# Attention scores from two float32r parts in both halves of the TensorE array, and row maxima of two key blocks read in one instruction

## The chip, the cores and the metric

The kernel runs on one core of a Trainium2 chip. The metric is the device time of one execution in microseconds (us). All times of the profile are of one profiled execution.

## The reference

Two transformer layers over `x` of 2 x 2048 tokens with 256 channels. The first has linear attention and a mixture of 8 experts; the second has full softmax attention and a key-value memory. The change touches the second layer's attention (16 heads of 16 channels), of which the reference reads:

```
qkv = (x @ Wqkv).reshape(b, l, 3, H, DH)
q, k, v = (qkv[:, :, 0], qkv[:, :, 1], qkv[:, :, 2])
q = q * cos + rotate_half(q) * sin
k = k * cos + rotate_half(k) * sin
scores = jnp.einsum('bqhd,bkhd->bhqk', q, k) * DH ** (-0.5)
attn = jax.nn.softmax(scores, axis=-1)
out = jnp.einsum('bhqk,bkhd->bqhd', attn, v).reshape(b, l, d) @ Wo
```

## The kernel before, in words

Each engine runs a program written out by hand; semaphores join them. Two stages matter here.

`stage_project` goes over 8 groups of 512 tokens. It computes q, k and v, rotates q and k, turns them so that channels lie on partitions (`T_ps`), and splits each into three bf16 parts whose sum is the float32 value: the high part on ScalarE (`high`), the remainder on VectorE (`remainders`), the middle part on ScalarE (`middle`), the low part on GpSimd (`lesser`). SyncE stores the parts in `qk_dram`.

`stage_attention` takes 32 heads (2 sequences of 16), each with 2048 queries and keys. A head's q and k stand in SBUF as six blocks of 16 rows (`Q_BLOCKS`, `K_BLOCKS`: the six products of parts that count), so that one bf16 matmul over 96 rows gives a score. Each score is computed twice. The first time, queries lie on partitions: for a tile `m` of 128 queries, four matmuls (`maximum`, one for each block `kb` of 512 keys) write into three banks of `mx_ps` in the order 0, 1, 0, 2, and VectorE takes the maximum of each bank (`maxima`, L1516). When a head's 16 tiles are through, the negated maxima are split into three bf16 parts on GpSimd, turned by one matmul (`turn_maxima`, L1624), and copied by DMA as three more rows of q, against rows of ones in k. The second time, keys lie on partitions: four matmuls (`scores`) over 99 rows for a tile `kt` of 128 keys write `sT_ps`; ScalarE takes the exponential in two halves (L1567); `weigh` multiplies by v and a block of ones, as four float32 matmuls in the four column groups of the array (L1616).

The loop over `kt` (16 turns a head, unrolled for four heads) does both at once: the maxima run 22 tiles ahead (one head and `LEAD` = 6 tiles), so there are 22 tiles of maxima before the loop, 490 turns with all the work, and 22 turns without maxima. TensorE runs its matmuls in program order. In one turn that is: `maximum` 0, `scores` 0 and 1 (of the next turn), `maximum` 1, `scores` 2, `maximum` 2, `scores` 3, `maximum` 3, `weigh`. `maximum` 2 writes the bank that `maximum` 0 wrote, so it waits until VectorE has read it:

```
pe.wait_ge(mx_read, t + 3 if BANK[kb] == 0 else t + 1)
```

A head's q and k are loaded two heads ahead by SyncE, on which the copies of the maxima's rows and the stores of the outputs stand too.

Of the kernel before, what the change touches and what calls it, by code (L numbers as in the profile page):

```python
# [16 lines left out]
BF16 = mybir.dt.bfloat16  # L17
# [60 lines left out]
def setup(nc, ctx, io):  # L78
# [9 lines left out]
    k.identb = sb("identb", [P, P], BF16)  # L88
# [10 lines left out]
def stage_modulation(k):  # L99
    nc, io = k.nc, k.io  # L100
    with ExitStack() as ctx:
# [17 lines left out]
        with nc.Block() as block:  # L119
# [37 lines left out]
            def _(dve):  # L157
# [18 lines left out]
                nc.vector.tensor_copy(k.identb[:], k.ident[:])  # L176
# [867 lines left out]
PARTS = 3  # L1044


def stage_project(k):
    nc, io = k.nc, k.io
    with ExitStack() as ctx:
# [16 lines left out]
        rest = sb("c_rest", [P, 2 * DC, GT])  # L1066
        upd = sb("c_upd", [P, G, D])
        parts = sb("c_parts", [P, 2 * DC, PARTS, GT], BF16)
# [11 lines left out]
        hi_ready, rest_ready, mid_ready, low_ready, parts_out = sem("c_hi"), sem("c_rest"), sem("c_mid"), sem("c_low"), sem("c_po")  # L1080

        with nc.Block() as block:
            @block.sync
            def _(sp):
# [6 lines left out]
                with sp.Fori(0, NG) as g:  # L1091
                    for c in range(2 * DC):
                        sp.wait_ge(low_ready, (g + 1) * 2 * DC + c + 1)
                        sp.dma_start(k.qk_dram[c, :, :, bass.ts(g, GT)].rearrange("a p n -> p a n"), parts[:, c]).then_inc(parts_out, 16)
# [3 lines left out]
            def _(pool):  # L1098
# [8 lines left out]
                def lesser(g):  # L1107

                    for c in range(2 * DC):
                        pool.wait_ge(mid_ready, g * 2 * DC + c + 1)  # L1110
                        nc.gpsimd.tensor_tensor(parts[:, c, 2, :], rest[:, c, :], parts[:, c, 1, :], ALU.subtract).then_inc(low_ready, 1)

                gather(0, 0)
                gather(0, 1)
                with pool.Fori(0, NG // 2 - 1) as i:
                    for u in range(2):
                        gather(i + 1, u)
                        lesser(i * 2 + u)
                lesser(NG - 2)
                lesser(NG - 1)  # L1120

            @block.vector
            def _(dve):
# [63 lines left out]
                def remainders(g):  # L1187

                    dve.wait_ge(T_done, (g + 1) * G)
                    for c in range(2 * DC):  # L1190
                        dve.wait_ge(hi_ready, g * 2 * DC + c + 1)

                        dve.wait_ge(low_ready, g * 2 * DC + c + 1)
                        V.scalar_tensor_tensor(rest[:, c, :], T_ps[:, c, :], 0.25 if c < DC else 1.0, parts[:, c, 0, :],
                                               ALU.mult, ALU.subtract).then_inc(rest_ready, 1)
# [35 lines left out]
            def _(act):  # L1231
# [27 lines left out]
                def middle(g):  # L1259

                    for c in range(2 * DC):
                        act.wait_ge(rest_ready, g * 2 * DC + c + 1)
                        nc.scalar.copy(parts[:, c, 1, :], rest[:, c, :]).then_inc(mid_ready, 1)

                def group(i, u, ahead):
# [12 lines left out]
                    middle(g)  # L1278
# [11 lines left out]
            def _(pe):  # L1290
# [3 lines left out]
                pe.nop().then_inc(low_ready, 2 * DC)  # L1294
# [25 lines left out]
                def group(g, ahead):  # L1320
                    pe.wait_ge(hT_ready, g + 1)
                    project(g, 0)
                    if not (isinstance(g, int) and g == 0):

                        pe.wait_ge(rest_ready, g * 2 * DC)
# [23 lines left out]
Q_BLOCKS = (0, 1, 2, 0, 1, 0)  # L1349
K_BLOCKS = (0, 0, 0, 1, 1, 2)  # L1350
Q_LOADS = ((0, 0, 3), (3, 0, 2), (5, 0, 1))
K_LOADS = tuple((n, part, 1) for n, part in enumerate(K_BLOCKS))
# [17 lines left out]
def stage_attention(k):  # L1370
    nc = k.nc
    ROWS = len(Q_BLOCKS) * DH
# [4 lines left out]
    BANK = (0, 1, 0, 2)  # L1377
    TURN = KT - LEAD + 2
    STORED = 16 * QB
    LOADS_PER = len(Q_LOADS) + len(K_LOADS)  # L1380
    with ExitStack() as ctx:
        sb, psum, sem = scratch(k, ctx)
        q = sb("t_q", [P, SLOTS, S], BF16)
        kk = sb("t_k", [P, SLOTS, S], BF16)
        v = sb("t_v", [P, SLOTS, KT, VW])
        probs = sb("t_p", [P, 2, S])
        peak = sb("t_peak", [P, 2, KT, QB])
        top = sb("t_top", [P, 2, KT])
# [8 lines left out]
        nT_ps = mx_ps[0:PARTS * KT, 2, 0:P]  # L1397

        qk_in = [sem(f"t_in{u}") for u in range(SLOTS)]
        ones_ready, v_ready, wo_in, wo_ready = sem("t_ones"), sem("t_vr"), sem("t_woi"), sem("t_wor")  # L1400
        mx_done, mx_read, top_ready, neg_steps, neg_ready = sem("t_mxd"), sem("t_mxr"), sem("t_top"), sem("t_ns"), sem("t_nr")
        nT_done, nT_ready, row_in = sem("t_nTd"), sem("t_nTr"), sem("t_row")
# [16 lines left out]
        with nc.Block() as block:  # L1419
            @block.sync  # L1420
            def _(sp):
                def load(n, u):

                    b, hd = n // H, n % H
                    for t, which, blocks in ((q, 0, Q_LOADS), (kk, 1, K_LOADS)):
                        src = k.qk_dram[bass.ds(which * DC + hd // HC, 1), :, bass.ds((hd % HC) * DH, DH), bass.ds(b * S, S)]
                        for at, part, count in blocks:
                            sp.dma_start(t[at * DH:(at + count) * DH, u, :],
                                         src[:, part:part + count].rearrange("o a d n -> (o a) d n")).then_inc(qk_in[u], 16)

                sp.nop().then_inc(o_out, STORED)
                load(0, 0)
                load(1, 1)
                sp.dma_start(wo[:], k.io["L1_Wo"].rearrange("(c p) n -> p c n", p=P)).then_inc(wo_in, 16)

                def rows(n, u):

                    sp.wait_ge(nT_ready, n + 1)
                    sp.dma_start(q[ROWS:ROWS + PARTS, u, :].rearrange("a (t n) -> a t n", n=P), negT[:]).then_inc(row_in, 16)
# [26 lines left out]
            def _(pool):  # L1466
                for u in range(SLOTS):
                    nc.gpsimd.memset(kk[ROWS:ROWS + PARTS, u, :], 1.0).then_inc(ones_ready, 1)
                pool.wait_ge(ones_ready, SLOTS)
                nc.gpsimd.memset(v[:, :, :, DH:], 1.0).then_inc(ones_ready, 1)  # L1470
# [5 lines left out]
                def split(n, u):  # L1476

                    wait_alone(pool, top_ready, n + 1)
                    w = u % 2
                    g = nc.gpsimd  # L1480
                    g.tensor_scalar_mul(neg[:, 0], top[:, w], -1.0).then_inc(neg_steps, 1)  # L1481

                    pool.wait_ge(nT_done, n + 1)
# [199 lines left out]

# [486 lines left out]
```

## Time and profile before

| | |
|---|---|
| median of 3 runs | 3071.86 us (3066.33 to 3074.3) |
| profiled execution, span | 3072.1 us |
| TensorE matmuls busy in it | 2701.2 us (88%) |
| VectorE busy | 2153.1 us (70%) |
| ScalarE busy | 1411.8 us (46%) |
| the 490 full turns of the attention loop | about 1147 to 2621 us of the span |

The profile gives no time of the profiled execution but its span; that stands 0.2 us from the median. Matmuls are pipelined: one's duration in the trace is longer than the distance to the next one's start, so distances between starts are what tells the cost.

### The profile page before, as it was taken

Reading aid. Unit: us, or ns where it says so; the run is one execution under the profiler, and the core shown is the slowest. Engines: PE = TensorE matmul, PEld = TensorE weight load, DVE = VectorE, ACT = ScalarE, POOL = GpSimd, SP = SyncE. Lnnn points to the kernel's source line nnn. Section 1 sums busy time; section 2 is a strip of 40 time slices with the busy share of each in tenths; the row PEclk is TensorE's granted clock in tenths of the full one; section 3 lists DMA queues with packets and bytes.
Section 4 is the critical chain, followed back from the end, with each engine's and each line's share of the span. In section 5 each row is a group of like instructions: output and inputs, shape, how many; then the busy total and the mean of one; then the engine's idle time right before and its main releaser. Section 6 shows DMA issues by size and latency. Waiting matters only on the chain. (4 is left out here: it accounts for less than half of the span.)

```text
span 3072.1 us, 46023 instructions
## 1 busy us (share of the span) xinstructions
PE 2701.2 (88%) x12398; PEld 1159.6 (38%) x12399; DVE 2153.1 (70%) x5116; ACT 1411.8 (46%) x1880; POOL 544.1 (18%) x658
## 2 busy tenths in 40 slices
PE   6967799999756569999999999999999999778876
PEld 3556655555433302222222222222222222245554
DVE  4657522222278678888888888888888888288886
ACT  1113011111123206666666666666666666745552
POOL 0022211111245300000000000000000000057775
PEclk8965599999978859999999999999999999988988
DMA  4145111111223210001000010000100000157766
GB/s 165 68 152 184 48 41 42 41 43 43 80 77 111 81 31 15 26 18 29 16 28 26 18 29 15 29 20 24 29 15 29 17 26 18 35 162 241 220 211 177
DMA packets 118273, 206.05 MB, mean 67 GB/s; under 512 B 22966, under 2 KB 73782, under 8 KB 117850
## 3 DMA queue, kind: packets, MB, share of 16 engines
q1 hardware_dynamic: 80682, 109.34, 11.1%
q0 software_dynamic: 27056, 85.09, 9.5%
q10 hardware_dynamic: 10368, 9.44, 0.9%
q8 instruction: 99, 1.62, 0.2%
q14 instruction: 68, 0.56, 0.1%
HBM read 156.21 MB, written 47.21 MB: 66 GB/s over the span
## 5 line engine op out<-in xcount | busy, mean ns | idle before, releaser
L1516 DVE TENSOR_REDUCE t_peak<-t_mx_ps 128x1 f32<-128x512 f32 x2048 | 1301.3, 685 | 247.7 <-PE t_mx_ps L1596 240.2
L1567 ACT ACTIVATE t_p<-t_sT_ps 128x1024 f32<-128x1024 f32 x1024 | 996.6, 1021 | 571.7 <-PE t_sT_ps L1604 569.6
L1596 PE MATMUL t_mx_ps<-t_k,t_q 96*128 96x512 bf16 x2048 | 803.8, 397 | 58.8 <-DMA t_k<-qk_dram 27.0
L1604 PE MATMUL t_sT_ps<-t_q,t_k 99*128 99x512 bf16 x2048 | 695.3, 383 | 0.6 <-ACT t_p L1567 0.2
L1616 PE MATMUL t_pv_ps<-t_p,t_v 128*32 128x512 f32 x4096 | 550.2, 609 | 0.6 <-ACT t_p L1567 0.6
L1596 PEld LDWEIGHTS t_mx_ps<-t_k,t_q 96*128 96x128 bf16 x2048 | 195.5, 97 | 809.4 <-DVE t_peak L1516 626.5
L1780 POOL DMA_INDIRECT p_Y<-in_L_table_dram,p_sl x256 | 257.8, 1007 | 170.7 <-DVE p_sl L1865 93.7
L1604 PEld LDWEIGHTS t_sT_ps<-t_q,t_k 99*128 99x128 bf16 x2048 | 198.9, 99 | 145.3 <-ACT t_p L1567 25.8
L1019 DVE TENSOR_TENSOR e_fuse<-e_u_ps,e_silu 128x512 f32<-128x512 f32 x72 | 49.8, 691 | 236.7 <-PE e_u_ps L952 236.7
L1481 POOL TENSOR_SCALAR t_neg<-t_top 128x16 f32<-128x16 f32 x32 | 8.1, 254 | 1010.1 <-DVE t_top L1519 1010.1
L1616 PEld LDWEIGHTS t_pv_ps<-t_p,t_v 128*32 128x32 f32 x4096 | 80.9, 108 | 221.4 <-issue 187.1
L2045 PE MATMUL p_out_ps<-p_Y,p_diag 128*128 128x256 f32 x512 | 135.7, 425 | 31.5 <-ACT p_diag L1972 31.4
L952 PE MATMUL e_g_ps<-wg,e_xT 128*128 x288 | 144.3, 624 | 12.4 <-DVE e_xT L1014 12.3
L929 POOL DMA_INDIRECT e_x<-h_dram,e_sl x73 | 69.2, 947 | 387.8 <-DVE e_sl L1027 387.8
L961 PE MATMUL e_y_ps<-wd,e_fuseT 128*128 x576 | 136.2, 379 | 0.9 <-DVE e_fuseT L1023 0.9
L952 PE MATMUL e_u_ps<-wu,e_xT 128*128 x288 | 136.2, 596 | 0.0
L2045 PEld LDWEIGHTS p_out_ps<-p_Y,p_diag 128*128 128x128 f32 x512 | 109.2, 216 | 67.0 <-ACT p_diag L1972 40.4
L2035 PE MATMUL p_sim_ps<-wsim,p_hT 128*128 128x512 f32 x256 | 119.2, 611 | 11.7 <-ACT p_hT L1956 6.9
L961 PEld LDWEIGHTS e_y_ps<-wd,e_fuseT 128*128 128x128 f32 x576 | 109.4, 190 | 46.2 <-issue 35.1
L989 ACT ACTIVATE e_silu<-e_g_ps 128x512 f32<-128x512 f32 x72 | 43.0, 597 | 177.8 <-PE e_g_ps L952 177.8
L995 ACT COPY e_y<-e_y_ps 128x256 f32<-128x256 f32 x72 | 26.9, 374 | 210.9 <-PE e_y_ps L961 210.9
L1312 PE MATMUL c_qk_ps<-c_wqkv,c_hT 128*128 128x512 f32 x128 | 78.6, 746 | 50.2 <-DVE c_rot L1184 49.0
(217 smaller groups left out, 2537.4 us busy)
## 6 DMA issues: line engine op xcount, KB each, us to landing
qk_dram<-c_parts SPq DMA_DIRECT2D x32, 384.0 KB, 2.4
t_k<-qk_dram SPq DMA_DIRECT2D x192, 64.0 KB
ys_dram<-e_y ACTq DMA_DIRECT2D x72, 128.0 KB, 1.7
od_dram<-t_o SPq DMA_DIRECT2D x128, 64.0 KB
od<-od_dram SPq DMA_DIRECT2D x16, 512.0 KB, 6.8
t_q<-qk_dram SPq DMA_DIRECT2D x32, 192.0 KB
x_res<-in_L_attn_x_dram SPq DMA_DIRECT2D x1, 4096.0 KB, 20.9
h_dram<-a_h SPq DMA_DIRECT2D x8, 512.0 KB, 2.8
```

The costliest lines, as they stand in the source:

```text
L929: nc.gpsimd.indirect_dma_start(X[:], None, k.h2_dram, bass.IndirectOffsetOnAxis(ap=sl[:, 0:1], axis=0)).then_inc(x_in, 16)
L952: mm = nc.tensor.matmul(ps[:], XT[:, c, :], w[:, bass.ds(e, 1), c, :], start=(c == 0), stop=(c == DC - 1))
L961: mm = nc.tensor.matmul(y_ps[:, 0:D], fuseT[:, c, :], k.wd[:, bass.ds(e, 1), c, :], start=(c == 0), stop=(c == FC - 1))
L1312: mm = nc.tensor.matmul(qk_ps[:], hT[:, c, s * P:(s + 1) * P], wqkv[:, c, 0:2 * D], start=(c == 0), stop=(c == DC - 1))
L1516: nc.vector.reduce_max(peak[:, w, m, kb:kb + 1], mx_ps[:, BANK[kb], :], AX.X).then_inc(mx_read, 1)
L1567: nc.scalar.activation(probs[:, kt % 2, hf * 1024:(hf + 1) * 1024].rearrange("p (j n) -> p j n", n=512), sT_ps[:, hf], ACT.Exp).then_inc(e ...
L1596: nc.tensor.matmul(mx_ps[:, BANK[kb], :], q[0:ROWS, u, m * P:(m + 1) * P], kk[0:ROWS, u, kb * 512:(kb + 1) * 512], start=True, stop=True). ...
L1604: mm = nc.tensor.matmul(sT_ps[:, hf, j, :], kk[0:ROWS + PARTS, u, kt * P:(kt + 1) * P], q[0:ROWS + PARTS, u, qb * 512:(qb + 1) * 512], sta ...
L1616: mm = nc.tensor.matmul(pv_ps[j * VW:(j + 1) * VW, :], v[:, u, kt, :], probs[:, kt % 2, j * 512:(j + 1) * 512], start=(kt == 0), stop=(kt ...
L1780: nc.gpsimd.indirect_dma_start(Y[:, u, j, :], None, io["L1_table"], bass.IndirectOffsetOnAxis(ap=sl[:, u, j:j + 1], axis=0)).then_inc(y_in ...
L2035: mm = nc.tensor.matmul(sim_ps[:, u % 2, n * 512:(n + 1) * 512], hT[:, c, u * P:(u + 1) * P], k.wsim[:, c, n * 512:(n + 1) * 512], start=( ...
L2045: mm = nc.tensor.matmul(out_ps[:, 0:D], diag[:, v % 2, j, :], Y[:, v, j, D:], start=(j == 0), stop=(j == PH - 1))
```

## The change

The parts become two, in float32r (a float32 whose mantissa is cut), so three blocks of 16 rows replace six, and 48 rows fit into half of the array's rows. q, k and the rows of maxima are loaded twice, at partitions 0 and 64 (`HALVES`). Matmuls that follow one another alternate between the halves. The middle part on ScalarE and the low part on GpSimd go; VectorE writes the second part. `maximum` 0 and 1 stand ahead of `scores` 0, write two neighbouring banks, and VectorE reads both in one instruction of 1024 elements. The last `maximum` of a tile (3, where it was 2) writes a bank that is free only when that first read is over. The maxima are negated in VectorE's last reduction, turned as float32 ahead of `maximum` 3, and split by VectorE in two instructions; GpSimd's five go.

```
-PARTS = 3
+PARTS = 2
...
-        parts = sb("c_parts", [P, 2 * DC, PARTS, GT], BF16)
+        parts = sb("c_parts", [P, 2 * DC, PARTS, GT], F32R)
...
-                        V.scalar_tensor_tensor(rest[:, c, :], T_ps[:, c, :], 0.25 if c < DC else 1.0, parts[:, c, 0, :],
-                                               ALU.mult, ALU.subtract).then_inc(rest_ready, 1)
+                        V.scalar_tensor_tensor(parts[:, c, 1, :], T_ps[:, c, :], 0.25 if c < DC else 1.0, parts[:, c, 0, :].bitcast(F32),
+                                               ALU.mult, ALU.subtract).then_inc(low_ready, 1)
...
-Q_LOADS = ((0, 0, 3), (3, 0, 2), (5, 0, 1))
-K_LOADS = tuple((n, part, 1) for n, part in enumerate(K_BLOCKS))
+Q_LOADS = ((0, 0, 2), (2, 0, 1))
+K_LOADS = ((0, 0, 1), (1, 0, 2))
+BLOCKS = 3
+HALVES = (0, 64)
...
-    BANK = (0, 1, 0, 2)
-    TURN = KT - LEAD + 2
+    READS = 3
+
+    BANKS = (((0, 1), (2,), (0,)), ((1, 2), (0,), (2,)))
+    TURN = KT - LEAD
...
+                for u in range(2):
+                    sp.wait_ge(ones_ready, 2 * (u + 1))
+                    load(u, u)
...
                 for u in range(SLOTS):
-                    nc.gpsimd.memset(kk[ROWS:ROWS + PARTS, u, :], 1.0).then_inc(ones_ready, 1)
+                    for half in HALVES:
+                        nc.gpsimd.memset(kk[half + 32:half + 64, u, :].bitcast(F32), 1.0).then_inc(ones_ready, 1)
...
+                    for r in reads:
+                        banks = BANKS[m % 2][r]
+                        dve.wait_ge(mx_done, (n * KT + m) * READS + r + 1)
+                        nc.vector.reduce_max(peak[:, w, m, r:r + 1], mx_ps[:, banks[0]:banks[-1] + 1, :].rearrange("p b n -> p (b n)"),
+                                             AX.X).then_inc(mx_read, 1)
...
                 def maximum(n, u, m, kb):
...
+                    r = max(kb - 1, 0)
+                    half, bank = HALVES[kb % 2 if kb < 2 else 0], BANKS[m % 2][r][kb if kb < 2 else 0]
+                    if kb != 1:
+                        pe.wait_ge(mx_read, (n * KT + m) * READS + r + 1)
+                    mm = nc.tensor.matmul(mx_ps[:, bank, :], q[half:half + ROWS, u, m * P:(m + 1) * P],
+                                          kk[half:half + ROWS, u, kb * 512:(kb + 1) * 512], start=True, stop=True)
...
+                    half = HALVES[0 if qb == 0 else 1]
...
                         peak_at(0)
-                        next_scores(0, 1)
                         peak_at(1)
+                        next_scores(0)
+                        next_scores(1)
+                        peak_at(2)
                         next_scores(2)
-                        peak_at(2)
+                        if kt == TURN and ahead >= 1:
+                            turn_maxima(n + 1, (u + 1) % 2, (n + 2) * KT * READS + (1 if ahead >= 2 else 0))
+                        peak_at(3)
                         next_scores(3)
-                        if kt == TURN + 1 and ahead >= 2:
-
-                            pe.wait_ge(nT_ready, n + 2)
-                        peak_at(3)
                         weigh(n, u, kt)
```

TensorE's program in one turn, before; `t_mx_ps` rows are `maximum`, `t_sT_ps` rows `scores`, `t_pv_ps` rows `weigh`, and the name in brackets is the semaphore waited for:

```order
L1596 MATMUL t_mx_ps<-t_k,t_q 128x512 [waits t_mxr]
L1603 ISA
L1604 MATMUL t_sT_ps<-t_q,t_k 128x512 [waits t_e]
L1604 MATMUL t_sT_ps<-t_q,t_k 128x512
L1595 REGISTER_ALU
L1596 MATMUL t_mx_ps<-t_k,t_q 128x512 [waits t_mxr]
L1603 REGISTER_ALU
L1604 MATMUL t_sT_ps<-t_q,t_k 128x512 [waits t_e]
L1595 REGISTER_ALU
L1596 MATMUL t_mx_ps<-t_k,t_q 128x512 [waits t_mxr]
L1604 MATMUL t_sT_ps<-t_q,t_k 128x512
```

The turn goes on with the fourth `maximum` and then `weigh`. The same turn in the changed kernel, from its second score on:

```order
L1579 MATMUL t_sT_ps<-t_q,t_k 128x512
L1567 REGISTER_ALU
L1568 MATMUL t_mx_ps<-t_k,t_q 128x512 [waits t_mxr]
L1578 REGISTER_ALU
L1579 MATMUL t_sT_ps<-t_q,t_k 128x512 [waits t_e]
L1567 REGISTER_ALU
L1568 MATMUL t_mx_ps<-t_k,t_q 128x512 [waits t_mxr]
L1579 MATMUL t_sT_ps<-t_q,t_k 128x512
L1586 REGISTER_ALU
L1591 MATMUL t_pv_ps<-t_p,t_v 32x512 [waits t_e]
L1591 MATMUL t_pv_ps<-t_p,t_v 32x512 x3
```

Ahead of these stand two `maximum` rows, of which the second has no wait, and the first score. The matmul that waits for the read of its own tile's first bank is now followed by one score and then `weigh`; before, it was followed by a score and a `maximum`.

VectorE's program from the start of the attention stage to its loop (all 16 tiles of the first head, 6 of the second), before and then changed:

```order
L1516 TENSOR_REDUCE t_peak<-t_mx_ps 128x1 [waits t_mxd] x64
L1519 TENSOR_REDUCE t_top<-t_peak 128x16 [waits t_mxr]
L1516 TENSOR_REDUCE t_peak<-t_mx_ps 128x1 [waits t_mxd] x9
L1525 CAST t_negT<-t_mx_ps 48x128 [waits t_row,t_nTd]
L1516 TENSOR_REDUCE t_peak<-t_mx_ps 128x1 [waits t_mxd] x15
```

Changed:

```order
L1485 TENSOR_REDUCE t_peak<-t_mx_ps 128x1 [waits t_mxd] x48
L1489 TENSOR_REDUCE t_neg<-t_peak 128x16 [waits t_mxr]
L1485 TENSOR_REDUCE t_peak<-t_mx_ps 128x1 [waits t_mxd] x2
L1496 CAST t_negT<-t_mx_ps 16x128 [waits t_nTd]
L1498 TENSOR_TENSOR t_negT<-t_mx_ps,t_negT 16x128 [waits t_nTh]
L1485 TENSOR_REDUCE t_peak<-t_mx_ps 128x1 [waits t_mxd] x16
```

A tile has three reads where it had four, and turning a head's maxima costs VectorE two instructions where it cost one.

## Rows read from the trace of the kernel before

**Rows 1.** The page: busy time of each engine, share of the span, instructions.
```profile
PE 2701.2 (88%) x12398; PEld 1159.6 (38%) x12399; DVE 2153.1 (70%) x5116; ACT 1411.8 (46%) x1880; POOL 544.1 (18%) x658
```
**Rows 2.** Busy time by stage: loads, maxima ahead, full turns, turns without maxima.
```profile
core 0: us, PE busy (x) PEld busy (x) DVE busy (x) ACT busy (x) POOL busy (x), PEclk, DMA share, GB/s
870.00:1060.00 190.00, 128.08 (x432) 73.84 (x432) 158.24 (x308) 61.92 (x134) 81.54 (x68) 0.90 0.26 86
1085.20:1147.00 61.80, 45.52 (x90) 6.12 (x91) 55.85 (x89) 0.00 (x0) 1.49 (x6) 0.50 0.06 16
1147.00:2621.00 1474.00, 1456.54 (x7871) 387.04 (x7873) 1254.81 (x2021) 972.71 (x1012) 44.20 (x179) 0.99 0.08 22
2621.00:2668.00 47.00, 45.33 (x269) 8.53 (x262) 2.59 (x6) 42.20 (x45) 1.09 (x5) 1.00 0.09 29
```
**Rows 3.** Timeline of one full turn: start, duration, engine, line, operation, count.
```profile
1503.24 0.10 PEld L1596 LDWEIGHTS t_mx_ps<-t_k,t_q 96*128 96x128 bf16 x1 [0.84 <-DVE t_peak L1516]
1503.24 0.39 PE L1596 MATMUL t_mx_ps<-t_k,t_q 96*128 96x512 bf16 x1
1503.47 0.60 PE L1604 MATMUL t_sT_ps<-t_q,t_k 99*128 99x512 bf16 x2
1503.67 2.54 DVE L1516 TENSOR_REDUCE t_peak<-t_mx_ps 128x1 f32<-128x512 f32 x4 [0.39 <-PE t_mx_ps L1596]
1504.42 0.39 PE L1596 MATMUL t_mx_ps<-t_k,t_q 96*128 96x512 bf16 x1
1504.65 0.38 PE L1604 MATMUL t_sT_ps<-t_q,t_k 99*128 99x512 bf16 x1
1504.87 0.38 PE L1596 MATMUL t_mx_ps<-t_k,t_q 96*128 96x512 bf16 x1
1505.18 1.06 PE L1616 MATMUL t_pv_ps<-t_p,t_v 128*32 128x512 f32 x8
1506.17 0.39 PE L1596 MATMUL t_mx_ps<-t_k,t_q 96*128 96x512 bf16 x1
```
**Rows 4.** VectorE's reductions of one and of two banks: ns min/median/max.
```profile
L1516 DVE TENSOR_REDUCE t_peak<-t_mx_ps x2048: 669/682/693, 1085.9 to 2621.2; 128x1 f32<-128x512 f32 x187
...
L1851 DVE TENSOR_REDUCE p_val<-p_sim_ps x32: 1189/1217/1223, 2700.5 to 3026.8; 128x16 f32<-128x1024 f32 x32
```
**Rows 5.** Weight loads and matmuls, bf16 and float32: ns min/median/max.
```profile
L1596 PEld LDWEIGHTS t_mx_ps<-t_k,t_q x2048: 95/96/152, 1085.2 to 2620.3; 96*128 96x128 bf16 x187
...
L1312 PEld LDWEIGHTS c_qk_ps<-c_wqkv,c_hT x124: 186/190/338, 871.0 to 1054.3; 128*128 128x128 f32 x124
L1312 PE MATMUL c_qk_ps<-c_wqkv,c_hT x124: 592/592/1220, 871.1 to 1054.7; 128*128 128x512 f32 x124
```
**Rows 6.** Timeline: a float32 matmul whose weight load came after a wait.
```profile
951.85 0.70 PE L1312 MATMUL c_qk_ps<-c_wqkv,c_hT 128*128 128x512 f32 x1 [0.70 <-DVE c_rot L1184]
```
**Rows 7.** Timeline of a short window: `weigh`'s four column groups.
```profile
1505.18 0.64 PE L1616 MATMUL t_pv_ps<-t_p,t_v 128*32 128x512 f32 x4
```
**Rows 8.** Timeline between the two stages.
```profile
1060.89 4.49 POOL L1111 TENSOR_TENSOR c_parts<-c_rest,c_parts 128x512 bf16<-128x512 f32 x4 [15.59 <-ACT c_parts L1263]
...
1070.92 7.02 POOL L1468 MEMSET t_k<- 3x2048 bf16 x4 [5.55 <-POOLq L1082]
1071.00 2.05 SPq L1428 DMA_DIRECT2D t_q<-qk_dram  x3
...
1085.25 1.03 PE L1596 MATMUL t_mx_ps<-t_k,t_q 96*128 96x512 bf16 x2 [27.04 <-DMA t_k<-qk_dram]
```
**Rows 9.** Turning a head's maxima: ns min/median/max.
```profile
L1624 PE MATMUL t_mx_ps<-identb,t_negp x32: 216/237/273, 1136.2 to 2628.0; 128*48 128x128 bf16 x32
L1525 DVE CAST t_negT<-t_mx_ps x32: 271/273/284, 1137.6 to 2628.3; 48x128 bf16<-48x128 f32 x32
```
**Rows 10.** Timeline of TensorE at the half clock.
```profile
1152.22 1.93 PE L1616 MATMUL t_pv_ps<-t_p,t_v 128*32 128x512 f32 x8
1154.09 0.61 PE L1596 MATMUL t_mx_ps<-t_k,t_q 96*128 96x512 bf16 x1
```

More of the change, by code:

```diff
@@ L16 @@
 F32 = mybir.dt.float32
-BF16 = mybir.dt.bfloat16
+F32R = mybir.dt.float32r
 I32 = mybir.dt.int32
@@ L1257, in high @@
                         nc.scalar.activation(parts[:, c, 0, :], T_ps[:, c, :], ACT.Copy, scale=0.25 if c < DC else 1.0).then_inc(hi_ready, 1)
[L1259 to L1263, printed above, removed]
                 def group(i, u, ahead):
@@ L1438, in rows @@
                     sp.wait_ge(nT_ready, n + 1)
-                    sp.dma_start(q[ROWS:ROWS + PARTS, u, :].rearrange("a (t n) -> a t n", n=P), negT[:]).then_inc(row_in, 16)
+                    for half in HALVES:
+                        for a in range(PARTS):
+                            sp.dma_start(q[half + ROWS + a:half + ROWS + a + 1, u, :].rearrange("a (t n) -> a t n", n=P).bitcast(F32),
+                                         negT[:, a, :].bitcast(F32)).then_inc(row_in, 16)
                 rows(0, 0)
@@ L1501, in turn @@
                         copy_v(n + 2, (u + 2) % SLOTS)
-                    if ahead >= 1:
-                        split(n + 1, (u + 1) % SLOTS)
                 turns(pool, turn)
@@ L1527, in _ @@
+                def turned(n):
+                    dve.wait_ge(nT_done, n + 1)
+                    if not isinstance(n, int) or n > 0:
+                        dve.wait_ge(row_in, ROW_LOADS * n)
+                    nc.vector.tensor_copy(negT[:, 0, :], nT_ps).then_inc(high_ready, 1)
+                    dve.wait_ge(high_ready, n + 1)
+                    nc.vector.tensor_tensor(negT[:, 1, :], nT_ps, negT[:, 0, :].bitcast(F32), ALU.subtract).then_inc(nT_ready, 1)
                 for m in range(KT):
-                    maxima(0, 0, m, range(QB))
+                    maxima(0, 0, m, range(READS))
@@ L1542, in turn @@
                         if lead:
-                            maxima(*tile, (0,))
-                        if kt == TURN + 1 and ahead >= 1:
+                            maxima(*tile, (0, 1))
+                        if kt == TURN and ahead >= 1:
                             turned(n + 1)
                         if lead:
-                            maxima(*tile, (1, 2, 3))
+                            maxima(*tile, (2,))
                 turns(dve, turn)
```

151 lines of the change are left out of this document (54 added, 97 removed).

## The prediction, made before the changed kernel was run

> **What bounds the kernel now.** I read busy times first. TensorE's matmuls cover 88% of the span [rows 1], but in the table by stage nearly half of the span is the 490 full turns of the attention loop: 1474 us, 3.01 us a turn, with TensorE's matmuls busy for 1456.54 us and VectorE for 1254.81 [rows 2]. Busy matmuls overlap, so that share does not say that TensorE is the bound; the timeline of one turn does. Its marks: the first `maximum` starts at 1503.24, VectorE's first read at 1503.67, the `maximum` that needs the bank of that read at 1504.42, `weigh` at 1505.18, the next turn's first `maximum` at 1506.17 [rows 3]. That is 0.43 + 0.75 + 0.76 + 0.99 = 2.93 us, and it is a chain as much as a queue: a bank is filled (0.43); it is read (0.68 [rows 4]) and the release reaches TensorE (0.07 more); a `maximum`, a score and a `maximum` follow, each some 0.22 after the one before, and 0.10 more passes until `weigh`, whose column groups are another shape of the array, may start; `weigh` takes 0.99. VectorE's four reads take 2.54 and then it waits 0.39. So in the turn as it stands, two things are nearly level: the matmuls one after another, and the chain matmul, read, matmul, `weigh`, which only the 0.76 and the 0.99 share. The rest of the 3.01 us a turn, 38 us over the loop, lies at the edges of heads and of the unrolled loop; I leave it.
>
> **The change, part by part.** Everything is set against the profiled 3072.1 us, which is 0.2 us from the median of the runs, 3071.86.
>
> *The turn.* If only quantities of work counted, it would gain. The first read now takes two banks. The trace has that operation in the last stage: a reduction over two banks of 512, 1211 ns in the mean of its group on the page and 1217 in the median, against 682 for one [rows 4]. VectorE's work falls from 2.54 to 2.54 - 2 x 0.68 + 1.21 = 2.39 us. But the chain is still there and has become longer at its read: `maximum` 3 writes the bank of `maximum` 0, waits for the whole two-bank read, and in TensorE's order `weigh` stands behind it. I rebuild the turn by its four links:
>
> - *Filling.* 0.43 as now, if `maximum` 0 and 1 run side by side. To it I add 0.11: the weights are now four bytes wide. A float32 load of 128 columns takes 190 ns where a bf16 load takes 96 [rows 5]; behind a running matmul both are hidden, but a float32 matmul whose load had to wait lasts 0.70 [rows 6] where it otherwise lasts 0.59 [rows 5], and in this loop the first `maximum`'s load starts only with the matmul itself [rows 3]. The bounds of this term are 0 (load hidden) and 0.11. Link: 0.54.
> - *Reading.* 1.21 + 0.07 = 1.28.
> - *To `weigh`.* `maximum` 3 and score 3 lie in different halves: one distance of 0.22 for both, 0.10 for the change of shape, and again 0.11, because the load of `maximum` 3 is the instruction that waits. Link: 0.43, where three matmuls took 0.76.
> - *`weigh`.* Unchanged, 0.99.
>
> Sum 3.24 us, 0.31 more than 2.93; times 490 it is +152 us. `maximum` 2 and scores 0 to 2 fit into the 1.28 us of the read, and the exponentials keep their slack, so they add nothing.
>
> The Trainium skill (TensorE: Matmul & The Clock Gate, section on weight-path perf modes) says that fast weight load is off for FP32 inputs; the trace agrees for float32 with its 190 against 96 ns, and no row here shows float32r. If float32r loads were as quick as bf16's, the turn by the same links would be 3.02.
>
> Two things in these links are shown by no row. *Do the halves run side by side?* The nearest row is `weigh`: its first four matmuls, one for each column group, all 0.61 to 0.62 long, lie within 0.64 us [rows 7], so four parts of the array do work at once. That is columns, not rows. Bounds: nothing gained (0.22 more in the first link, 0.22 more in the third) and full overlap. I take full overlap. The same page of the Trainium skill (Part 3, packing small matmuls) says that matmuls in distinct row groups run concurrently; with it the sum is 3.24, and without it 3.68. *How fast is a float32r matmul of 512 columns?* Bounds: 0.22, as bf16's [rows 3], and 0.43. The upper one comes from `weigh`: 8 instructions in four groups, so two waves, in about 0.99, or 0.43 a wave with the change of shape off at each end; a float32 product needs two such instructions. I take 0.22, since the change has to make up the cut mantissa with a second part, which it would not if the array did the passes of float32. At 0.43 both links grow by 0.21: 3.66.
>
> *Turning the maxima.* One matmul of 237 ns and one copy of 273 ns a head [rows 9] become a float32 transposition and two VectorE instructions. VectorE has the room (0.8 us idle a turn). The transposition now stands ahead of `maximum` 3, on the chain, and has a shape of its own; I take 0.2 us more a head (0 to 0.5): +6 us. GpSimd's split was not on any path.
>
> *Projection stage.* Eight groups in 190 us [rows 2]. 32 ScalarE and 32 GpSimd instructions go. In the middle of the stage they run beside VectorE's and TensorE's exchange; at its end they do not: GpSimd's last four run until 1065.4, of which about 4 us come after VectorE's last remainder [rows 8]. I take -8 us in all (-15 to 0).
>
> *Into the attention stage.* Loads began at 1071.00 and the first `maximum` at 1085.25 [rows 8]. Now the first load waits for two memsets; four took 7.02, so 1.75 each, +3.5. A head's q and k are twice the bytes, and 14 us pass between the first issue and the first matmul: another 0 to 14 us, I take 4.5. Together +8. Later loads have some 25 us and are hidden.
>
> *Maxima ahead of the loop.* 22 tiles in 61.80 us, 2.81 each, at a granted clock of 0.50 [rows 2]. Less VectorE work (2.39) against slower matmul to read exchange: 0, with -6 to +10. *The 22 turns without maxima:* 47 us, 2.14 each, ScalarE busy 42.20 [rows 2]; -2.
>
> Sum: 152 + 6 - 8 + 8 + 0 - 2 = +156, so 3228 us.
>
> **The rivals.**
>
> *Quantities count, the chain does not: faster.* If TensorE got through the pairs and VectorE were the bound, a turn would be 2.39 us: -0.54 x 490 = -265, with the other terms 2811 us. For it: VectorE's 81% of a turn, and the four pairs that take four distances of 0.22 off TensorE. Against it: `maximum` 3's wait and the order after it, which the program shows. It decides if the links sum to less than 2.93; with the others as taken, the two-bank read would have to last under 0.90 instead of 1.21, or with free weight loads under 1.12.
>
> *Weight loads stay hidden.* Links 0.43 + 1.28 + 0.32 + 0.99 = 3.02: +44 for the loop, +48 in all, 3120 us. For it: queued loads are hidden now. Against it: the two that count start with their matmuls.
>
> *No overlap of the halves, or a slow float32r matmul.* 3.68 or 3.66 a turn: about +0.74 x 490 = +363, 3440 us. For it: no row shows either. With both at once some 4.5 us a turn, over 3800.
>
> *The clock.* The half clock was granted while TensorE only fed maxima, and full clock in the loop [rows 2]. With pairs TensorE works less of each turn. If the loop fell to 1.2 GHz, matmuls of 0.39 would last 0.61 and `weigh` 1.87 instead of 0.99 (1152.22 to 1154.09 [rows 10]): 0.88 + 2 x 0.22 + 2 x 0.11 more, 4.8 us a turn, near 3990 us.
>
> *No change.* The read's 0.53 and the 0.33 taken from the third link would have to cancel with part of the loads: only if the pair started `weigh` earlier than I think. Little speaks for it.
>
> **How the numbers follow.** My forecast, slower by the longer chain with its weight loads, gets 0.52; hidden loads 0.16; no overlap or slow matmul 0.13; quantities only, faster, 0.11; the clock 0.04; no change 0.04. The predicted time is the first's, 3228. The range of 3100 to 3450 holds the first three cases with their spread (weight loads one after another inside a pair would give 3.46 a turn, 3335) and leaves out the rest. About 0.3% (9 us) is what a measurement of this kernel can tell from no change; faster 0.12, same 0.04, slower 0.84.
>
> **What would show it.** In the loop of the changed kernel: first read about 0.54 after the first `maximum`; the two-bank read 1.2 us; `maximum` 3 starting 0.07 after the read's end, not earlier; `weigh` 0.43 after that; `maximum` 0 and 1 starting within some 0.02 to 0.1 us of each other; a turn of 3.2 us; VectorE busy about 74% of the loop instead of 85%. I am wrong if `maximum` 3 does not wait for the read, if the second of a pair starts 0.2 us after the first, if a float32r matmul's duration is near 0.59 rather than 0.38, or if the granted clock of the loop leaves 1.0 for long.

## The result, and the profile after

The changed kernel takes 3279.8 us (median of 4 runs, 3269.41 to 3285.94), the one before 3071.3 in the same session: a ratio of 1.0687, 95% interval 1.0661 to 1.0713. It is slower, by 52 us more than the 3228 I had predicted, inside the range. The profiled execution has a span of 3267.6 us against 3072.1, and all that follows divides these 195.5 us.

The page's busy times, against [rows 1]: TensorE's matmuls fall from 88% to 76%, VectorE from 70% to 65%, and no engine has a larger share (ScalarE is busy 34 us longer, weight loads 53 us, in a span that is 196 us longer).

```profile
PE 2471.5 (76%) x12398; PEld 1212.1 (37%) x12399; DVE 2134.0 (65%) x4635; ACT 1445.6 (44%) x1848; POOL 480.9 (15%) x470
```

By stage, against [rows 2], same columns: loads of the attention stage, maxima ahead, full turns, turns without maxima.

```profile
core 0: us, PE busy (x) PEld busy (x) DVE busy (x) ACT busy (x) POOL busy (x), PEclk, DMA share, GB/s
1060.00:1089.50 29.50, 0.00 (x0) 0.00 (x0) 0.00 (x0) 0.00 (x0) 13.26 (x11) 0.50 0.24 74
1089.50:1149.50 60.00, 47.69 (x89) 18.70 (x89) 53.14 (x68) 0.00 (x0) 0.00 (x0) 0.50 0.10 34
1149.50:2804.50 1655.00, 1230.51 (x7871) 425.79 (x7875) 1245.92 (x1561) 1021.93 (x1011) 11.63 (x29) 0.96 0.10 34
2804.50:2852.00 47.50, 44.82 (x269) 13.81 (x269) 2.68 (x7) 42.31 (x46) 0.00 (x0) 1.00 0.09 29
```

The full turns took 1474 us and take 1655; VectorE is busy for 75% of that. One turn, against [rows 3]:

```profile
1500.41 0.50 PE L1568 MATMUL t_mx_ps<-t_k,t_q 48*128 48x512 f32 x1 [0.85 <-DVE t_peak L1485]
1500.85 1.06 PE L1591 MATMUL t_pv_ps<-t_p,t_v 128*32 128x512 f32 x8
...
1501.84 0.49 PE L1568 MATMUL t_mx_ps<-t_k,t_q 48*128 48x512 f32 x2
...
1502.17 0.40 PE L1579 MATMUL t_sT_ps<-t_q,t_k 50*128 50x512 f32 x2
...
1502.38 1.82 DVE L1485 TENSOR_REDUCE t_peak<-t_mx_ps 128x1 f32<-128x1024 f32 x2 [0.74 <-PE t_mx_ps L1568]
...
1503.66 0.50 PE L1568 MATMUL t_mx_ps<-t_k,t_q 48*128 48x512 f32 x1 [0.84 <-DVE t_peak L1485]
```

Read the starts. Maximum 3 at 1500.41, `weigh` at 1500.85, the next tile's maxima 0 and 1 together at 1501.84, the two-bank read at 1502.38, the next maximum 3 at 1503.66: 0.43 + 0.99 + 0.54 + 1.28 = 3.24 to 3.25 us. Of 458 turns that ran wholly at full clock, 428 take that; their median is 3.248, where the kernel before has 2.929. The bracket at each maximum 3 says what it costs: TensorE stands idle 0.85 us in every turn, waiting for the two-bank read. The single instructions, against [rows 4, 5, 9] (the first line mixes the reads of one bank, some 0.69 us, with those of two, whose median is 1225 ns):

```profile
L1485 DVE TENSOR_REDUCE t_peak<-t_mx_ps x1536: 668/692/1226, 1090.4 to 2804.5; 128x1 f32<-128x512 f32 x128, 128x1 f32<-128x1024 f32 x64
...
L1568 PEld LDWEIGHTS t_mx_ps<-t_k,t_q x2048: 182/183/330, 1089.5 to 2804.0; 48*128 48x128 f32 x187
L1568 PE MATMUL t_mx_ps<-t_k,t_q x2048: 386/496/795, 1089.5 to 2804.0; 48*128 48x512 f32 x187
...
L1599 PE MATMUL t_mx_ps<-ident,t_neg x32: 269/277/380, 1135.4 to 2806.1; 128*16 128x128 f32 x32
...
L1496 DVE CAST t_negT<-t_mx_ps x32: 269/269/280, 1135.8 to 2806.4; 16x128 fp32r<-16x128 f32 x32
```

What TensorE waited for in the loop, in total, number and longest:

```profile
PE t_mx_ps L1568 <- DVE t_peak L1485: 380.5, 459, 0.9
PE t_mx_ps L1599 <- DVE t_peak L1485: 25.3, 30, 0.9
PE t_mx_ps L1568 <- issue: 14.8, 6, 2.7
PE t_mx_ps L1568 <- DMA t_k<-qk_dram: 3.4, 10, 1.0
```

The 195.5 us: first `weigh` 1.6 later; from it to the last maximum 1650.2 against 1468.3, +181.9; the turns without maxima +0.3; the last stage, whose code is the same, +11.8. Of the 182 the links make 156 (490 x 0.319, from the two medians). The half clock is enough to account for the other 26. The granted clock is at half for 118 us of this loop, 12 of them at its start and the rest in stretches of 7 to 20 us; before, it was for 24 us, 4 of them at the start. A turn at half clock takes 4.71 us (fifteen whole ones; `weigh` below takes 1.86 of it where it takes 0.99, while VectorE's 1.22 stays), so 118 us of such turns do the work of 82 and lose some 37; at the same proportion, an estimate, the 24 us before lost some 8.

```profile
1241.39 0.80 PE L1568 MATMUL t_mx_ps<-t_k,t_q 48*128 48x512 f32 x2 [1.05 <-DMA t_k<-qk_dram]
...
1244.54 1.93 PE L1591 MATMUL t_pv_ps<-t_p,t_v 128*32 128x512 f32 x8
1246.40 0.79 PE L1568 MATMUL t_mx_ps<-t_k,t_q 48*128 48x512 f32 x2
```

The clock falls at the first of these lines, behind a wait of 1.05 us for a head's k, and stays at half for 20.5 us. Another 79 us follow the loop's six returns, and 7 us begin at 1521.3, behind a wait of 0.25 for k.

Between the stages, against [rows 8]: the projection stage ends 14 us sooner (the memsets start at 1056.85 instead of 1070.92), and the loads eat it. The first maximum stands 29 us behind the first load where it stood 14 behind. It waits for the first head's k, whose bytes have doubled. The issues of the second head, which come behind those of the first, take 8.72 and 9.34 us.

```profile
1056.85 14.76 POOL L1458 MEMSET t_k<- 32x2048 f32 x8 [78.76 <-POOLq L1079]
...
1060.53 2.57 SPq L1411 DMA_DIRECT2D t_q<-qk_dram  x4
...
1065.42 8.72 SPq L1411 DMA_DIRECT2D t_q<-qk_dram  x4
...
1089.52 0.79 PE L1568 MATMUL t_mx_ps<-t_k,t_q 48*128 48x512 f32 x2 [41.28 <-DMA t_k<-qk_dram]
```

### The profile page after: what moved, and what is told of

It reads as the page before. It is cut to its first block and busy times, and to the rows that moved or that the text cites. A ratio compares the mean times of both kernels' runs of the same rounds, so it can differ in the third digit from the quotient of the medians.

```text
span 3267.6 us, 44011 instructions
## 1 busy us (share of the span) xinstructions
PE 2471.5 (76%) x12398; PEld 1212.1 (37%) x12399; DVE 2134.0 (65%) x4635; ACT 1445.6 (44%) x1848; POOL 480.9 (15%) x470
## 5 line engine op out<-in xcount | busy, mean ns | idle before, releaser
L1485 DVE TENSOR_REDUCE t_peak<-t_mx_ps 128x1 f32<-128x512 f32 (+1 forms) x1536 | 1281.1, 865 | 451.8 <-PE t_mx_ps L1568 451.6
L1540 ACT ACTIVATE t_p<-t_sT_ps 128x1024 f32<-128x1024 f32 x1024 | 1046.2, 1024 | 726.9 <-PE t_sT_ps L1579 726.7
L1568 PE MATMUL t_mx_ps<-t_k,t_q 48*128 48x512 f32 x2048 | 750.4, 498 | 451.9 <-DVE t_peak L1485 392.0
L1568 PEld LDWEIGHTS t_mx_ps<-t_k,t_q 48*128 48x128 f32 x2048 | 301.0, 194 | 1145.9 <-DVE t_peak L1485 1007.5
L1579 PE MATMUL t_sT_ps<-t_q,t_k 50*128 50x512 f32 x2048 | 596.6, 435 | 1.6 <-ACT t_p L1540 0.3
L1591 PE MATMUL t_pv_ps<-t_p,t_v 128*32 128x512 f32 x4096 | 566.8, 626 | 0.6 <-ACT t_p L1540 0.6
L1579 PEld LDWEIGHTS t_sT_ps<-t_q,t_k 50*128 50x128 f32 x2048 | 295.6, 193 | 25.1 <-ACT t_p L1540 21.8
L1464 POOL COPY t_v<-v 128x256 f32 (+1 forms) x32 | 12.7, 400 | 1636.0 <-PE t_pv_ps L1591 1636.0
L2014 PE MATMUL p_out_ps<-p_Y,p_diag 128*128 128x256 f32 x512 | 144.6, 446 | 72.0 <-ACT p_diag L1941 72.0
```

Of the source, the lines that this page charges most:

```text
L1485: nc.vector.reduce_max(peak[:, w, m, r:r + 1], mx_ps[:, banks[0]:banks[-1] + 1, :].rearrange("p b n -> p (b n)"), AX.X).then_inc(mx_read, 1)
L1540: nc.scalar.activation(probs[:, kt % 2, hf * 1024:(hf + 1) * 1024].rearrange("p (j n) -> p j n", n=512), sT_ps[:, hf], ACT.Exp).then_inc(e ...
L1568: mm = nc.tensor.matmul(mx_ps[:, bank, :], q[half:half + ROWS, u, m * P:(m + 1) * P], kk[half:half + ROWS, u, kb * 512:(kb + 1) * 512], st ...
L1579: mm = nc.tensor.matmul(sT_ps[:, hf, j, :], kk[half:half + ROWS + PARTS, u, kt * P:(kt + 1) * P], q[half:half + ROWS + PARTS, u, qb * 512: ...
L1591: mm = nc.tensor.matmul(pv_ps[j * VW:(j + 1) * VW, :], v[:, u, kt, :], probs[:, kt % 2, j * 512:(j + 1) * 512], start=(kt == 0), stop=(kt ...
L2014: mm = nc.tensor.matmul(out_ps[:, 0:D], diag[:, v % 2, j, :], Y[:, v, j, D:], start=(j == 0), stop=(j == PH - 1))
```

## The experiments

Ratios are to the kernel before; "turn" is the distance of two `weigh` at full clock.

**One part undone: the two-bank read.** Halves and float32r stay, each maximum has its own read, and maximum 3 waits for the first alone.

```
-    READS = 3
+    READS = 4
...
-    BANKS = (((0, 1), (2,), (0,)), ((1, 2), (0,), (2,)))
+    BANKS = ((0, 1, 2, 0), (2, 1, 0, 2))
...
-                        nc.vector.reduce_max(peak[:, w, m, r:r + 1], mx_ps[:, banks[0]:banks[-1] + 1, :].rearrange("p b n -> p (b n)"),
-                                             AX.X).then_inc(mx_read, 1)
+                        nc.vector.reduce_max(peak[:, w, m, r:r + 1], mx_ps[:, BANKS[m % 2][r], :], AX.X).then_inc(mx_read, 1)
...
-                        pe.wait_ge(mx_read, (n * KT + m) * READS + r + 1)
+                        pe.wait_ge(mx_read, (n * KT + m) * READS + max(kb, 1))
```

> The changed kernel with one edit undone: VectorE reads the banks of maximum 0 and 1 in two instructions of 512, and maximum 3 waits for the first alone. By the chain theory the read link falls from 1.28 to 0.75 us, the turn from 3.24 to 0.54 + 0.75 + 0.43 + 0.99 = 2.71 us although VectorE's work grows from 2.39 to 2.54: 490 x -0.53 = -260, near 3015 us. Rival, the two-bank read is not on the path and what costs is elsewhere (loads, half clock): the time stays near 3280, or rises with VectorE's work.

Measured: 3215.04 us, ratio 1.0457 (1.0426 to 1.0489). The turn is 2.71, as worked out (the link from the first read to maximum 3 is 0.75 where it was 1.28), but there are only 365 such turns: the clock is at half in 27% of the loop, a turn there takes 4.17, and the mean is 3.30. The two-bank read costs the 0.54 us a turn, which at full clock throughout would be 265 us; the run gained 65, and something else took the rest back.

**Another part undone: the width.** The parts are bf16, two of them, so the scores lack the third part; the structure is that of the changed kernel. The casts to float32 that go with the type are left out here.

```
-F32R = mybir.dt.float32r
+F32R = mybir.dt.bfloat16
```

> The changed kernel with bf16 in place of float32r for the two parts of q, k and the maxima (two bf16 parts hold fewer digits, so this leaves out the third part's share of the scores). Same order, same halves, same reads. If the 0.11 us in the first link and in the third are the weight loads, the turn falls to 0.43 + 1.28 + 0.32 + 0.99 = 3.02 us: 490 x -0.22 = -108, and half the bytes on the way into the stage take off some 10 more: near 3160. Rival, the loads were hidden and the 0.11 is something of the half array: the turn stays at 3.24 and only the loads' 10 us go.

Measured: 3125.52 us, 1.0167 (1.0148 to 1.0185). Turn 3.03 against 3.25: the first link and the third lose 0.11 each (0.43 and 0.32), so two exposed loads cost 0.22. The loads from memory are half as large too, and the first maximum comes 16 us behind the first of them instead of 29, at 1075.7 instead of 1089.5. Even with bf16 this structure loses, by 1.7%.

**The halves side by side, undone:** all maxima and scores in one half.

```
-                    half, bank = HALVES[kb % 2 if kb < 2 else 0], BANKS[m % 2][r][kb if kb < 2 else 0]
+                    half, bank = 0, BANKS[m % 2][r][kb if kb < 2 else 0]
...
-                    half = HALVES[0 if qb == 0 else 1]
+                    half = 0
```

> The changed kernel with every maximum and score in the lower half of the array (the upper copies are loaded and not used). If pairs in the two halves really run side by side, undoing it puts 0.22 us into the first link and 0.22 into the third: a turn of 3.68, 490 x +0.44 = +215, near 3495 us. Rival, the halves share something and pairs gain little: under 50 us more.

Measured: 4415.64 us, 1.4364 (1.434 to 1.4389). The whole loop runs at half clock, so the forecast of the time, made at full clock, missed by far; against the half-clock turn of the changed kernel it can be read: 5.57 against 4.71, two distances of 0.43, as the mechanism has it (0.22 each at full clock by the forecast, which this run cannot show).

**`weigh` ahead of maximum 3**, with score 3 moved to the lower half.

```
-                    half = HALVES[0 if qb == 0 else 1]
+                    half = HALVES[qb % 2 if qb < 2 else 3 - qb]
...
                         next_scores(2)
+                        next_scores(3)
+                        weigh(n, u, kt)
...
                         peak_at(3)
-                        next_scores(3)
-                        weigh(n, u, kt)
```

> The changed kernel with another order in the turn: maximum 0 and 1, scores 0 and 1, maximum 2 and score 2, score 3 (in the lower half), weigh, and only then maximum 3. By the chain theory weigh then fills the time in which maximum 3 waits for the two-bank read, and the turn is what TensorE needs for all its matmuls, 0.22 + 0.24 + 0.24 + 0.32 + 0.99 + 0.33 = 2.35 to 2.45 us, level with VectorE's 2.39: 490 x -0.8 = -390, near 2890 us, faster than the kernel before. Rival, the exponentials become the bound (score 3 to exponential to score 2 of the next turn): over 3.0 a turn, above 3150. Rival, the half clock takes over as TensorE's share falls or rises: a turn of 3.2 or more in long stretches of granted clock 0.5.

Measured: 3623.87 us (3525.45 to 3667.64); the runs lie 4% apart, so no ratio is given, but the quickest is 15% above the kernel before. The turn at full clock is 2.93, not 2.45. I had freed `weigh` from one wait and missed the next link: maximum 3 now comes after `weigh`, its read later still, and the next tile's maximum 2 waits for that bank: 0.53 + 0.75 + 0.66 + 1.00. And in the profiled execution, of 3650.3 us, 77% of the loop is at half clock. The quickest run had a mean clock of 0.761 over its span where that one had 0.717 and the changed kernel 0.901. What brought the clock down here stays open: no wait of TensorE in the loop was over 3.2 us, and the longest stretch lasted 1055 us, from a wait of 2.4 us for k on.

So with separate reads and with the early `weigh` the turn was shorter and the clock ate it. My theory then: TensorE has too much idle time in a turn. Two kernels fill it with repeats of score 2: four of them in the changed kernel, as below, and two in the one with separate reads.

```
+                    for _ in range(4 if qb == 2 else 0):
+                        nc.tensor.matmul(sT_ps[:, 1, 0, :], kk[half:half + ROWS + PARTS, u, kt * P:(kt + 1) * P],
+                                         q[half:half + ROWS + PARTS, u, qb * 512:(qb + 1) * 512], start=True, stop=True)
```

> The changed kernel with score 2 of every turn run five times instead of once into the same bank; the four repeats leave no result, and they stand where TensorE waits for the two-bank read (score 2 starts at 1502.42, maximum 3 at 1503.66; four more at 0.24 us each fit in). Theory: the half-clock stretches in the loop (7% of it, 106 us) follow from the time in which TensorE has nothing to do; with the repeats the full-clock turn stays at 3.24 to 3.25 us, the half-clock share falls to 2 to 3% and the time to about 3255 (25 less than 3280). Rival one: work more brings the half clock sooner, as any limit on total work would; the share rises over 10% and the time over 3310. Rival two: the half clock has nothing to do with it, time within 10 of 3280.

> The kernel of e1_separate_reads (four reads of one bank; 3215.04 us, full-clock turn 2.71, 27% of its loop at half clock) with score 2 of every turn run three times instead of once into the same bank; the two repeats leave no result and lie ahead of maximum 3, which waits for the first read. Theory: what e1 lost to the half clock came from TensorE's idle time; the turn at full clock stays at 2.71 and the half-clock share falls to a few per cent, so that the time comes near 3000 to 3040, faster than both kernels. Rival one (more work, more half clock): share over 27%, time over 3240. Rival two (no bearing): 3215.

Measured: 3302.7 us, 1.0746 (1.0701 to 1.0792), and 3257.79, 1.0602 (1.0577 to 1.0627). The theory falls. The full-clock turns are the same (3.24 to 3.25; 2.71), the half-clock share is too (8% for 7%; 27% for 27%), and only the half-clock turns grow, to 5.57 and 4.72. Filling TensorE's waits within a turn did not hold the clock up. So I read what it did just ahead of each fall, which I should have done after the first run. The waits of TensorE in the loop of the kernel with separate reads, and the place of one:

```profile
PE t_mx_ps L1565 <- DMA t_k<-qk_dram: 130.0, 25, 6.9
PE t_mx_ps L1565 <- DVE t_peak L1484: 118.8, 383, 0.3
...
PE t_mx_ps L1565 <- issue: 15.8, 6, 2.8
```

```profile
1978.57 1.06 PE L1587 MATMUL t_pv_ps<-t_p,t_v 128*32 128x512 f32 x8
...
1984.94 0.80 PE L1565 MATMUL t_mx_ps<-t_k,t_q 48*128 48x512 f32 x2 [5.31 <-DMA t_k<-qk_dram]
```

Twenty-five times TensorE waits some 5 us for a head's k; here the clock is at half from 1983.2 to 2003.7. Its loads are issued from 1957.5, 5 us into the head and behind its stores, and take 27 us; they are wanted ten turns after the head's beginning, which is 32.5 us at 3.25 a turn and 27.1 at 2.71. The faster turn had outrun the loads: 5 + 27 us are 5 too many for 27.1.

**The loads a head earlier**, on the kernel with separate reads and on the changed kernel. The fourth slot belongs to the head that has just ended, so it is free.

```
-                for u in range(2):
+                for u in range(3):
...
-                    if ahead >= 2:
-                        load(n + 2, (u + 2) % SLOTS)
+                    if not isinstance(n, int) or n + 3 < HEADS:
+                        load(n + 3, (u + 3) % SLOTS)
```

> The kernel of e1_separate_reads with the loads of q and k issued three heads ahead instead of two (four slots are there; the fourth belongs to the head that has just ended). In e1 TensorE waits 5.3 to 5.9 us in most heads for a load of k, and the half clock follows each such wait. Theory: both go; turn at full clock 2.71, a head 16 x 2.71 + 0.8 = 44 us against 54.6, half clock in 5 to 10% of the loop after the loop's edges, loop about 1410 to 1440 us instead of 1616, total 3010 to 3040, faster than both kernels. Rival: the half clock in e1 has a cause in the turn itself, so that only the waits go (about 25 x 5.5 = 137 us) and the half clock stays over 20%: 3080 to 3120. Second rival: the loads are bound by the DMA queues' rate (26 us for a head) and collide with the rows of the maxima: waits of L1595 or of the scores appear, and the time is over 3120.

> The changed kernel with the loads three heads ahead. In its trace TensorE waits 0.2 us at most for a load (eight turns of 3.25 are 26 us, as long as a head's loads take), so nothing should change: 3270 to 3285. Rival: the two-bank kernel too loses its 28 us in the loop beyond the links to late loads: 3250 or less.

Measured: 2989.86 us, ratio 0.9739 (0.9709 to 0.9769), faster than both kernels; and 3262.68, 1.063 (1.06 to 1.0661). By the ratio the second is 0.57% below the changed kernel's 1.0687, or 17 us, and the two intervals just touch; its trace shows 3.4 us of waits for k gone and its loop 4 us shorter, with the half clock still 7% of it. (The expectation had two things wrong: the changed kernel waited for k ten times, up to 1.05 us, not 0.2; and its loads have ten turns, not eight.) The half clock of the loop is 118 us as before, now 106 of them behind the six returns. So the late loads were a small part of the 26 us at most, as ten turns of 3.25 let expect, and how much of the 17 us is real stays open. The waits of the first, and its loop in the table of windows behind that of the kernel it came from:

```profile
PE t_mx_ps L1565 <- DVE t_peak L1484: 134.4, 435, 0.3
PE t_mx_ps L1595 <- DVE t_peak L1484: 27.4, 30, 1.0
PE t_mx_ps L1565 <- issue: 15.2, 6, 3.0
```

```profile
1156.80:2772.50 1615.70, 1331.36 (x7853) 478.90 (x7852) 1237.92 (x2045) 1004.59 (x1008) 11.62 (x29) 0.87 0.11 35
```

```profile
1155.40:2547.60 1392.20, 1214.50 (x7853) 448.03 (x7852) 1233.36 (x2045) 1005.56 (x1008) 11.67 (x29) 0.97 0.12 40
```

The 130 us of waits are gone, and with them some 347 of 430 us at half clock: 224 us in all for issuing the same transfers earlier.

**The loop's return.** What is left of the half clock in the first of these, 84 us, stands behind the "issue" rows, but for 12 us at the loop's start. The same place in the changed kernel:

```profile
1807.37 1.06 PE L1591 MATMUL t_pv_ps<-t_p,t_v 128*32 128x512 f32 x8
...
1810.86 0.50 PE L1568 MATMUL t_mx_ps<-t_k,t_q 48*128 48x512 f32 x2 [2.43 <-issue]
```

Nothing releases that matmul: the engines are at the branch of the loop over four heads (L1391), and the clock is at half from 1811.4 to 1821.7. The edit writes the loop out:

```
-            with eng.Fori(0, HEADS // SLOTS - 1) as i:
+            for i in range(HEADS // SLOTS - 1):
```

> The kernel of g1_separate_early_loads with the attention stage's loop over seven times four heads written out, so that no engine branches there; the work and its order are the same. In g1 TensorE stands still for 2.3 to 3.0 us at each of the six returns of the loop and the granted clock is at half for 3 to 17 us behind each. Theory: the half clock follows the standstill, and both go: 6 x 2.6 = 16 us of waits and some 26 us of half-clock loss (77 us of turns at 4.17 that would take 2.71); the loop falls from 1392 to some 1350 us and the half-clock share to under 1%; 2945 to 2965. Rival: straight code arrives late in other places, since every instruction is then new; the standstills come more often and the time stays at 2990 or rises. Second rival: the half clock comes at its own times whatever TensorE does, the share stays at 5%: 2975.

Measured: 2958.94 us, 0.9649 (0.9617 to 0.9681), as the theory had it. The changed kernel itself was not run with the loop written out. In this one no "issue" row is left, the only half clock in the loop is the 16 us at its start, and its mean clock is 0.99:

```profile
PE t_mx_ps L1565 <- DVE t_peak L1484: 141.4, 455, 0.3
PE t_mx_ps L1595 <- DVE t_peak L1484: 30.0, 30, 1.0
```

```profile
1155.00:2500.00 1345.00, 1174.85 (x7796) 406.45 (x7794) 1224.48 (x2030) 1009.56 (x1000) 11.62 (x29) 0.99 0.12 41
```

The Trainium skill (TensorE: Matmul & The Clock Gate, section HAM oscillation) tells of a kernel that waits for a transfer at each tile and starts each tile at the low clock. The waits for k above agree with it: behind each of the 24 that lasted over 1 us the clock was at half, for 7 to 27 us.

**The kernel before, reordered,** to see whether its own turn is bound by the chain.

```
-                        peak_at(2)
                         next_scores(3)
+                        weigh(n, u, kt)
+                        peak_at(2)
...
-                        weigh(n, u, kt)
```

> The kernel before with the same instructions, but in each turn the order maximum 0, scores 0 and 1, maximum 1, scores 2 and 3, weigh, maximum 2, maximum 3 instead of weigh last. If its turn is bound by the chain bank, read, maximum, weigh, then taking weigh out from behind the wait for the bank of the first read gives 2.54 to 2.85 us a turn (VectorE's four reads are 2.54; TensorE's matmuls one behind another 2.85) and 2850 to 3000 us. Rival: both are level, since the matmuls one behind another take 2.9 anyway, or weigh now waits for the exponentials: 3071 or slower.

Measured: 3398.74 us, 1.1069 (1.1043 to 1.1096); the turn is 3.58 instead of 2.93. Its timeline:

```profile
1505.15 0.60 PE L1596 MATMUL t_mx_ps<-t_k,t_q 96*128 96x512 bf16 x2
...
1506.33 0.39 PE L1596 MATMUL t_mx_ps<-t_k,t_q 96*128 96x512 bf16 x1 [0.57 <-DVE t_peak L1516]
...
1507.73 1.06 PE L1616 MATMUL t_pv_ps<-t_p,t_v 128*32 128x512 f32 x8
1508.73 0.60 PE L1596 MATMUL t_mx_ps<-t_k,t_q 96*128 96x512 bf16 x2
```

Maximum 2 now follows `weigh`, and the next tile's maximum 0 writes the same bank: 1.18 from maximum 2 through its read to maximum 0, 1.40 of matmuls, 1.00 of `weigh`. It is the mistake of the early `weigh` again: an order takes one wait out of the chain and puts the read of another bank in. So this run does not tell what bound the kernel before. Its own trace does, in part:

```profile
1504.12 0.38 PE L1604 MATMUL t_sT_ps<-t_q,t_k 99*128 99x512 bf16 x1
```

```profile
PE t_mx_ps L1596 <- issue: 16.5, 6, 3.7
```

Maximum 2 starts 0.30 behind this score (1504.42), where matmuls follow one another by 0.22: the wait for the bank cost that turn some 0.08 us, and the table of waits of its loop has no row for VectorE. The chain was nearly level with the queue of matmuls before; the change made it longer by 0.32.

**The last stage** was tried twice, with instructions that do nothing on VectorE.

```
+                for _ in range(64):
+                    dve.nop()
```

In the second there are 320 of them, right behind the last maximum.

> The changed kernel with 64 instructions that do nothing on VectorE at the end of the attention stage, so that the last stage's code lies elsewhere in VectorE's stream. Theory: the 11.6 us more in the last stage, whose code is the same in both kernels, are stretches in which VectorE waits for no one at the loop's branch (18.6 us in five), and depend on where the code lies; the rest after the last weigh moves from 417 by 5 us or more, to between 400 and 425. Rival: it comes from data or from the clock, and stays within 2 us of 417. The attention loop is not touched: 3.37 us a turn in the mean.

> The changed kernel with 320 instructions that do nothing on VectorE after its last maximum, where it has nothing to do for some 40 us. The last stage took 399.6 and 406.6 us in the two kernels with four reads in a turn, whose VectorE program is some 300 instructions longer, and 412.5 to 418.5 in those with three. Theory: the place of the last stage's loop in VectorE's program decides whether it stalls at the loop's branch; with 320 more the stalls (18.6 us in five) go and the rest is 400 to 407, the time about 3266. Rival: it stays 415 to 418.

Measured: 3276.6 us (1.0675), with 416.6 us behind the last `weigh`, and 3261.69 (1.0634) with 413.9; the changed kernel had 417.4. VectorE's waits there, of the changed kernel and of that with 320:

```profile
DVE p_gk L1840 <- issue: 20.0, 5, 4.5
DVE p_val L1820 <- issue: 18.6, 5, 5.5
```

```profile
DVE p_gk L1841 <- issue: 19.5, 5, 4.0
DVE p_val L1821 <- issue: 15.6, 5, 3.6
```

Before, and in the kernels with four reads, no such rows are there, and their stage takes 399 to 406 us. Every kernel with three reads has them, and takes 412 to 418. That they are the 12 us is likely, that the place in VectorE's program makes them was not shown: 64 and 320 instructions more did not remove them. The cause stays open.

## Why the prediction was right, and where it was not

- *The chain bounds the turn, not the quantities*: right. Filling 0.54, reading 1.28, to `weigh` 0.43, `weigh` 0.99 were forecast; the medians at full clock are 0.542, 1.279, 0.432, 0.996. Separate reads gave back 0.54 a turn.
- *0.11 for each weight load that waits*: right; 183 ns a load, and bf16 saved 0.22 a turn.
- *The halves side by side, float32r at bf16's pace*: right; two maxima start 3 ns apart, one half costs two distances more (seen at half clock), and one follows another in a half by some 0.24 (I took 0.22).
- *Turning the maxima, +6*: nothing. A turn with it, where no load is late, takes 0.21 more than a plain one, but before it took 0.26 more.
- *Projection -8, into the attention stage +8*: measured -14 and, to the first maximum, +18; with -3 for the maxima ahead of the loop, 1.6 us is left at the first `weigh`. That the three errors cancel is luck: the loads took 15 us more, beyond the 14 that I had allowed, because of their bytes (with half of them, 29 us became 16).
- *Edges of heads and of the loop, 38 us left as they were*: this step failed, by 20 us once the 6 for turning are counted. Behind the loop's returns (six waits, 14.8 us in all, where they were 16.5) the half clock now lasts 10 to 20 us each time, where it lasted 3 to 7, and each turn in it loses 1.46. Why it lasts longer was not shown. I had the half clock only as a rival for the whole loop, at 3990 and 4.8 us a turn; it came for 7%, at 4.71.
- *Later loads hidden*: not quite. Ten waits for k take 3.4 us in all, and the half clock follows two of them for 27 us.
- *The last stage unchanged*: failed, +11.8.

The sum 156 should have been 196: 4 more in the links, 20 in the loop beside them, 4 at its ends, 12 in the last stage. Of the rivals, hidden weight loads (3120) is answered by the 0.22, no overlap (3440) by the 3 ns; "quantities only" (2811) was never near: it needed VectorE as the bound, and VectorE was busy for 75% of the loop, as the forecast had it (74%).

## What to carry to other kernels

Draw the chain of bank, read, release and the matmuls queued behind, and add its links from one timeline; it gave the turn to 0.01 us. Merging two short reads saves work on the reader and lengthens the time until the first bank is free: on a chain that is a loss. After a gain, look first at what TensorE waited for just ahead of each fall of its clock; here transfers issued one head earlier were worth 224 us, and a written-out loop another 31.

## What was not expected of the hardware

- After a standstill of 2.3 to 3 us the granted clock fell to half (1.2 GHz), at each of the loop's six returns in the changed kernel and in the one with early loads, and in the kernel before at five of six (2.27 us at 1918.1, then 7 us at half; but nothing behind 2.64 us at 1532.9). In the changed kernel it also fell behind 1.05 us, while waits of 1.17 us in the reordered one had no fall behind them. An idle 0.85 us in every turn did not bring it down, but for one stretch of 7 us behind a turn with 0.25 us more. Filled turns did not keep it up.
- With everything in one half the clock stayed at half for the whole loop (0.50), although TensorE never waited for more than 1.2 us. Why stays open.
- With `weigh` early, matmuls of different halves do not start in program order. At 2000.01 maximum 3 starts together with the next tile's maximum 1, and maximum 0, which stands between them, follows 0.59 us later in maximum 3's half (the trace tells them apart by their semaphores: maximum 0 signals none, maximum 1 waits for none). The Trainium skill (TensorE: Matmul & The Clock Gate, Part 3) has matmuls start and end strictly in program order; the measurement decides, and who signals with one semaphore for both halves should mind it.
